# The second feed-forward's routing logits, made experts by tokens and turned back

**Trace summary.** How to read it: one execution, slowest core, us unless ns; L and a number is a source line. 1 busy time by engine, 2 the same in 40 slices (tenths; PEclk the granted TensorE clock), 3 DMA queues, 4 the chain that set the end, 5 groups by cost and what they waited for, 6 DMA issues and landing times.

```text
span 3102.7 us, 38070 instructions
## 1 busy us (share of the span) xinstructions
PE 2788.7 (90%) x13772; PEld 1502.6 (48%) x13772; DVE 1774.2 (57%) x3723; ACT 1292.9 (42%) x2681; POOL 1526.5 (49%) x943
## 2 busy tenths in 40 slices
PE   4668989988998889988868999999899999999998
PEld 2455555655555534433335555555545454444443
DVE  5899999999999742222246666665433434222222
ACT  4557577675765401110126666767612220111111
POOL 5999999999999512211135555554300000111212
PEclk7669999999998989999989999999999999999999
DMA  5444545545545579999930000002034223999997
GB/s 183 147 165 154 192 167 165 195 164 176 174 161 179 184 259 359 347 341 337 331 107 1 28 28 28 28 29 74 28 115 171 97 85 87 307 345 345 342 353 213
DMA packets 198957, 557.80 MB, mean 180 GB/s; under 512 B 24880, under 2 KB 26800, under 8 KB 198256
## 3 DMA queue, kind: packets, MB, share of 16 engines
q1 hardware_dynamic: 180624, 513.27, 48.0%
q0 software_dynamic: 17088, 40.90, 5.8%
q10 hardware_dynamic: 1056, 1.18, 0.1%
HBM read 479.50 MB, written 75.79 MB: 179 GB/s over the span
## 4 chain that ended last, share of the span: by engine, by line
PE 42%; DMA 8%; DVE 4%; SPq 4%; ACT 3%; POOL 2%; issue 2%; POOLq 0%; DVEq 0%; ACTq 0%
PE bank L1099 7%; PE bank L998 5%; PE bank L1019 5%; PE bank L1146 4%; DMA arena<-in_w_up 4%; PE bank L1203 3%; PE bank L1033 3%; DMA out<-arena 3%; PE bank L1125 3%; PE bank L1180 3%; PE bank L1168 2%; SPq L2037 2%; ACT arena L1717 2%; POOL arena L1892 2%; PE bank L1192 1%
## 5 line engine op out<-in xcount | busy, mean ns | idle before, releaser
L1796 POOL TENSOR_TENSOR arena<-arena 128x1024 f32<-128x1024 f32 x256 | 605.3, 2365 | 7.1 <-PE bank L970 4.0
L1654 ACT ACTIVATE bank<-arena 128x512 f32<-128x512 f32 x512 | 346.3, 689 | 316.8 <-DVE arena L1292 198.6
L1892 POOL TENSOR_TENSOR arena<-arena 128x2048 f32<-128x2048 f32 (+3 forms) x128 | 296.6, 2320 | 285.8 <-DVE arena L1522 285.8
L970 PE MATMUL bank<-arena 128*128 128x128 f32 x2048 | 308.5, 304 | 137.8 <-POOL arena L1802 137.6
L970 PEld LDWEIGHTS bank<-arena 128*128 128x128 f32 x2048 | 262.4, 157 | 223.9 <-POOL arena L1802 176.8
L1717 ACT ACTIVATE arena<-arena 128x256 f32<-128x256 f32 (+3 forms) x512 | 285.9, 561 | 189.6 <-DVE arena L1513 159.2
L1802 POOL TENSOR_TENSOR arena<-arena 128x512 f32<-128x512 f32 x256 | 333.3, 1302 | 19.8 <-DVE arena L1292 19.8
L1099 PE MATMUL bank<-arena 128*64 128x352 f32 x2048 | 333.5, 481 | 0.0
L1292 DVE TENSOR_TENSOR_SCAN arena<-bank,arena 128x512 f32<-128x512 f32 x256 | 310.9, 1214 | 25.5 <-POOL arena L1796 19.4
L1292 DVE TENSOR_TENSOR_SCAN bank<-bank,arena 128x512 f32<-128x512 f32 x256 | 308.5, 1205 | 0.0
L1019 PE MATMUL bank<-arena 128*128 128x512 f32 x640 | 288.3, 593 | 9.1 <-ACT arena L1673 9.1
(11 more groups left out here) (139 smaller groups left out, 4130.9 us busy)
## 6 DMA issues: line engine op xcount, KB each, us to landing
arena<-scratch_bc SPq DMA_DIRECT2D x128, 1024.0 KB, 5.4
arena<-in_w_gate SPq DMA_DIRECT2D x128, 704.0 KB
arena<-in_w_up SPq DMA_DIRECT2D x128, 704.0 KB
arena<-in_w_down SPq DMA_DIRECT2D x128, 512.0 KB
arena<-in_w_down SPq DMA_DIRECT2D x128, 192.0 KB
scratch_x<-arena SPq DMA_DIRECT2D x16, 1024.0 KB, 4.6
scratch_xn<-arena SPq DMA_DIRECT2D x15, 1024.0 KB, 4.2
arena<-scratch_x SPq DMA_DIRECT2D x44, 256.0 KB, 6.0
```

The lines of the kernel that those rows point to most:

```text
L970: i = nc.tensor.matmul(y[:, t * P:(t + 1) * P], w[:, n, t * P:(t + 1) * P], p.ident, is_transpose=True, start=False, stop=g == GROUPS - 1 ...
L1654: nc.scalar.activation(bank[p.da_bank(k, n)][:, :], block_of(p.dt, b, c), ACT.Exp, scale=p.alog[:, c, state:state + 1]).then_inc(*p.decaye ...
L1796: nc.gpsimd.tensor_tensor(out=p.hb[k % HB], in0=over(block_of(p.dtx, b, c), 1, NG), in1=p.bc[k // 2 % NBC][:, 0], op=ALU.mult).then_inc(*p ...
L1892: nc.gpsimd.tensor_tensor(out=own, in0=own, in1=over(p.rden[:, k % 2, :], 2, width), op=ALU.mult).then_inc(*p.divided.up(k))
```

**Old kernel.**

| what | us |
|---|---|
| median of 3 runs | 3107.45 (3102.59 to 3108.86) |
| profiled execution, time | 3104.51 |
| profiled execution, span | 3102.7 |
| PE (TensorE matmul) busy | 2788.7 (90%) |
| VectorE / ScalarE / GpSimd busy | 1774.2 / 1292.9 / 1526.5 |
| second feed-forward's routing front, about | 2240 to 2630 of the span |
| its expert stage, about | 2630 to the end |

**Computes.**

```python
logits = x @ gate_w.T                      # [tokens, 64 experts]; x: layer-normed [tokens, 512]
scores = softmax(logits, axis=-1)
topk_w, topk_i = top_k(scores, 6)
# each sequence, each expert: its first 64 tokens, SwiGLU, weighted sum back to the tokens
shared = silu(x @ sw_gate) * (x @ sw_up) @ sw_down
return y + shared
```

**Modification.** In m = 1 the logits are made the other way round: the gate's weights are stationary (64 columns), the normed tokens move (512 columns), channel chunks 0 and 1 go to output partitions 0 to 63 and chunks 2 and 3 to partitions 64 to 127 (`gate_wide`). ScalarE copies the 128x512 bank to memory (`wide_out`), and `gate` multiplies each 128x128 tile of it with `twin`, two 64x64 identities stacked, which adds the halves and turns the tokens back onto the partitions. The copy's memory is the first gather buffer's. `fold`, in both feed-forwards, turns the masks of two quads, now side by side, with four 128x128 transposes in place of eight matmuls. In the plan one shared unit moves from behind `route_exp` to between `wide_out` and `gate`; the first quad has both, the last neither.

```diff
@@ front_plan
-        plan += [("route_max", m, q), ("route_exp", m, q)] + units.spend(1) + some_picks()
+        plan += [("route_max", m, q), ("route_exp", m, q)] + units.spend(int(q == 0)) + some_picks()
@@
-            plan += some_picks() + units.spend(1) + [("gate", m, q + 1), ("logit", m, q + 1)]
+            plan += some_picks() + units.spend(1) + [("gate_wide", m, q + 1), ("wide_out", m, q + 1)]
             ready.add(q + 1)
+            plan += units.spend(int(q + 1 not in BARE)) + [("gate", m, q + 1), ("logit", m, q + 1)]
@@ batch_steps (tail of the attention)
-        add(5, [("gate", m, q)], [("logit", m, q)])
+        add(5, [("gate_wide", m, q)], [("wide_out", m, q)])
+        add(6, [("gate", m, q)], [("logit", m, q)])
@@ route_memory
-        f["mask"] = [sb.cut([QT, E]) for _ in range(2)]
+        f["masks"] = sb.cut([QT, 2 * E])
+        f["mask"] = [f["masks"][:, :, h * E:(h + 1) * E] for h in range(2)]
@@ gather_memory
+        self.ff[m]["wide"] = self.ff[m]["xe"][0][:, 0:BANK]
@@ gate, TensorE
+        if m == 1:
+            PE.wait_ge(p.twin_set)
+            PE.wait_ge(ring.taken_by["act"], "gate_wide", m, q)
+            for t in range(QT):
+                i = nc.tensor.matmul(logits[:, t, :], p.ff[m]["wide"][:, t * P:(t + 1) * P], p.twin, start=True, stop=True)
+            i.then_inc(*ring.made.up("gate", m, q))
+            return
@@ TensorE
+    def gate_wide(m, q):
+
+        f = ("F", m, q)
+        ring = p.ring_of(f)
+        xnT, gw, out = p.ff_xnT[m][q], p.ff[m]["gw"], bank[ring.bank("gate_wide", m, q)]
+        PE.wait_bank(ring, "gate_wide", m, q)
+        PE.wait_ge(p.gate_w, m)
+        PE.wait_ge(ring.taken_by["act"], "turn", f, HC - 1)
+        for c in range(HC // 2):
+            for h in range(2):
+                n = h * HC // 2 + c
+                i = nc.tensor.matmul(out[h * E:(h + 1) * E, :], gw[:, n, :], xnT[:, n, :],
+                                     start=c == 0, stop=c == HC // 2 - 1)
+        i.then_inc(*ring.made.up("gate_wide", m, q))
@@ fold, TensorE
-        for h in range(2):
-            for t in range(QT):
-                x = nc.tensor.matmul(out[h * E:(h + 1) * E, t * P:(t + 1) * P], f["mask"][h][:, t, :], p.ident,
-                                     start=True, stop=True)
+        for t in range(QT):
+            x = nc.tensor.transpose(out[:, t * P:(t + 1) * P], f["masks"][:, t, :], p.ident)
@@ ScalarE
+    def wide_out(m, q):
+        ring = p.ring_of(("F", m, q))
+        A.wait_ge(ring.made, "gate_wide", m, q)
+        if q > 0:
+            A.wait_ge(p.ring_of(("F", m, q - 1)).made, "gate", m, q - 1)
+        nc.scalar.copy(p.ff[m]["wide"], bank[ring.bank("gate_wide", m, q)][:, :]).then_inc(
+            *ring.taken_by["act"].up("gate_wide", m, q))
@@ GpSimd, constants
+        nc.gpsimd.tensor_tensor(out=p.twin, in0=p.ident[:, 0:E], in1=p.ident[:, E:], op=ALU.add).then_inc(
+            *p.twin_set.up())
```

More of the change, by code:

```diff
@@ L89 @@
 NORMED_EARLY = ("F", 1, 0)
+BARE = ()
 RING_W, RING_X, RING_Y = (6, 5), (3, 3), (2, 3)
@@ L595, in memory @@
     def memory(self, sb):
-        self.ident, self.half = sb.cut([P]), sb.cut([8])
+        self.ident, self.half, self.twin = sb.cut([P]), sb.cut([8]), sb.cut([E])
         start = sb.at
@@ L751, in semaphores @@
         sig = self.counter
-        made_by = {"turn": "turn", "bc": "bc", "dtr": "dtr", "dt": "dt", "gate": "gate", "sg": "sg", "su": "su",
+        made_by = {"turn": "turn", "bc": "bc", "dtr": "dtr", "dt": "dt", "gate": "gate", "gate_wide": "gate_wide", "sg": "sg", "su": "su",
                    "sd": "sd", "fold": "fold", "merge": "merge", "lists": "lists", "xturn": "xturn", "down": "down",
@@ L756, in semaphores @@
         taken_by = {"turned": ("turn", "act"), "bc_out": ("bc", "act"), "dtr_out": ("dtr", "act"),
-                    "dt_out": ("dt", "act"), "logit": ("gate", "act"), "silu": ("sg", "act"), "hid": ("su", "dve"),
+                    "dt_out": ("dt", "act"), "logit": ("gate", "act"), "wide_out": ("gate_wide", "act"), "silu": ("sg", "act"), "hid": ("su", "dve"),
                     "so": ("sd", "dve"), "folded": ("fold", "dve"), "merge": ("merge", "dve"), "lists": ("lists", "dve"),
@@ L775, in semaphores @@
         self.consts_set = Signal(self, "consts_set", [(i,) for i in range(2)])
+        self.twin_set = Signal(self, "twin_set", [()])
         self.summed_up = sig("stats_made", "stats")
@@ L1207, in tensor_engine @@
     work = {"constants": constants, "barrier": barrier, "turn": turn, "bc": bc, "dtr": dtr, "dt": dt, "sum": y_sum,
-            "gate": gate, "sg": shared_gate, "su": shared_up, "sd": shared_down, "fold": fold, "merge": merge,
+            "gate": gate, "gate_wide": gate_wide, "sg": shared_gate, "su": shared_up, "sd": shared_down, "fold": fold, "merge": merge,
             "lists": lists, "xturn": x_turn, "up": expert_up, "flip": flip, "down": expert_down,
@@ L1743, in scalar_engine @@
             "dt_out": dt_out, "soft_exp": soft_exp, "soft_ln": soft_ln, "decay_w": decay_w, "scan": decay,
-            "logit": logit, "silu": silu, "route_exp": route_exp, "up": expert_gate, "flip": flipped, "scale": scale,
+            "logit": logit, "wide_out": wide_out, "silu": silu, "route_exp": route_exp, "up": expert_gate, "flip": flipped, "scale": scale,
             "mask": exped, "pcopy": probs_flipped, "weighed": weighed}
```

**Effect.** New time over old: 0.9966, so close to no change.

The kernel after took 3094.95 us, median of 17 runs (3087.09 to 3113.73); the kernel before, run beside it, 3104.18 us (3099.26 to 3116.44, 17 runs). The two medians lie 9.2 us apart. The ratio estimated from all the runs is 0.9966, with a 95% interval of 0.9952 to 0.9979: about 10.6 us less (6.5 to 14.9) of 3104.

The account below looks back on a forecast made before the run. TensorE was taken to bound the second feed-forward's routing front; 7 us from gates, 4 from folds and about 1 from the first feed-forward's last fold make 12 us, less 2 us for new waits: 3097.5 us, between 3090 and 3106.

Parts of the forecast that it names:

- the rival: Theory B of the experiments: the gain comes from the plan's new spacing, whatever the products cost; no chance given.
- TensorE bounds the front, so what leaves it leaves the time: Second feed-forward's routing front: TensorE busy in all 50 us of 2300 to 2350, so work removed there saves time.
- The halves run together, 1.75 us for the wide product, 0.9 for turning back, 1.0 us saved a quad: Second feed-forward's gates: 3.7 us each becomes about 1.75 plus 0.9 us, saving 7 us over seven quads.
- Nothing gained in the first quad, since no unit covers the copy: First quad, at the attention's tail: ScalarE copy uncovered, so its gate's saving was counted as nothing.
- A fold saves 1.0 us, four times: Second feed-forward's folds: 1.6 us each becomes 0.55, saving 4 us, plus about 1 us at the first feed-forward's last fold.
- 2 us of new waits, in the last quad above all: Taken off the saving: last quad has one shared unit less between its gate and the last fold.
- The expert stage shifts and doesn't stretch: Expert stage after the front: begins earlier by what the front saves, its weight stream released by its own first products.
- The other side, new waits of 2.5 us a quad: Shortened spacing behind `route_exp` and the extra bank: TensorE waits in seven quads, 17 us, ending near 3113 us.
- The 12 us: Total forecast saving before waits: 7 us from gates, 4 us from folds, about 1 us from the first feed-forward's last fold.

**Why the prediction came out right, and where its steps were off.**

The main cause is TensorE instruction time taken out of a stretch in which TensorE has next to no idle time. From the attention's last values product to the second feed-forward's first expert product, the front, the kernel took 393.65 us before and 384.49 us after. 1.7 us of the latter are one product at a lowered clock; without them the front is 382.8 us, 10.85 less than before. Read from the start of one product to the start of the next, the eight gates took 28.8 us of TensorE's time before and 21.8 after, the four folds 6.0 and 1.9: 11.1 us. A wait for DMA was 0.1 us shorter, and the other products of the front took 0.4 us more.

Shown by experiment (each front is given without the 1.7 us where the clock fell): with the old fold put back the front took 387.0 us; with the new fold alone and the old gate 389.0; and with the change's plan kept but the four chunk products sent one after the other through one column half, 398.4 us. That last kernel was no faster than before (ratio 1.0010, 0.9998 to 1.0022). So the rival, that the plan's new spacing brings the gain, falls, and the gate's gain comes from the two halves working at once.

Point by point, of the forecast 3097.5 us against 3107.45, 10 us less (measured: 0.9966, 10.6 us less, 6.5 to 14.9):

- *TensorE bounds the front, so what leaves it leaves the time.* Right. It was busy in all 50 us of 2300 to 2350 before and after. "Never rests" was too strong: in the front TensorE waited 2.45 us behind a DMA and 1.40 us for VectorE ahead of the first expert product, and after the change it still did (2.31 and 1.40).
- *The halves run together, 1.75 us for the wide product, 0.9 for turning back, 1.0 us saved a quad.* Right in mechanism, a little too large. The parts measured 1.86 and 0.84 us, and the gate of before 3.61 by starts, where the forecast had used 3.7, its busy time: 0.9 us saved. A passage from full-width products to the 64-column ones or back cost some 0.1 us: the full-width neighbour ahead took 3.53 us and the one behind 3.54, in place of 3.43. The Trainium skill, "TensorEngine Tiling (Array Packing)", section "Key Properties", says that tiles work independently and that a change of tiling mode drains the engine. The trace agrees on the first, with 1.87 us on two halves against 3.57 on one for the same four matmuls; the 0.1 us at a passage fits the second, though no row shows a drain as such.
- *Nothing gained in the first quad, since no unit covers the copy.* Wrong. The plan puts one of the attention's output products between the two parts, 3.54 us long, and the copy takes 0.59; this gate fell from 3.62 us to 1.87 + 0.83. It is the eighth saving of 0.9 us, and it made up for the other seven being smaller than forecast.
- *A fold saves 1.0 us, four times.* Right for the products themselves: 1.51 to 0.44 us, 4.1 us in all. In the last fold of the first feed-forward, also forecast with 1 us, the step from its start to VectorE's next operation fell from 1.59 to 0.66 us, and from the fold's start to the first expert product of that feed-forward the kernel took 42.19 us before and 41.08 after, 1.1 us less. Whether that reached the end is open: the stretch behind it moves by up to 8 us between executions.
  These are that fold's rows, timeline of PE before and after; the first expert product behind it starts at 1123.39 and at 1122.38:

```profile
1081.20 1.55 PE L1050 MATMUL bank<-arena 128*64 128x128 f32 x16 [2.40 <-DVE arena L1381]
```

```profile
1081.30 0.63 PE L1079 MATMUL bank<-arena 128*128 128x128 f32 x4 [2.40 <-DVE arena L1409]
```

- *2 us of new waits, in the last quad above all.* Wrong in kind. TensorE had no idle time between the last gate and the last fold. What did appear is another loss of nearly that size: behind a DMA wait that was there before as well (2.45 us before, 2.31 after), one product took 5.23 us in place of 3.54. The same drop also came with the old gate and the new fold alone, so the new gate isn't what brings it. It came in all four traces of kernels with the new fold and in neither of the two with the old fold, so it may belong to the fold; one trace of each kernel leaves that open.
- *The expert stage shifts and doesn't stretch.* Right: 471.7 us before, 472.1 after, and 471.4 to 471.9 in the four experiments, whether it began early or late.
- *The other side, new waits of 2.5 us a quad.* Didn't come. What was close to it is the copy: with the shared unit put back where it had been, TensorE waited 0.69 us for the copy in seven quads, and the front took 388.7 us at full clock, so it kept 5.0 us of the 10.85 (the whole kernel: 0.9981, 0.9970 to 0.9993). About half of the change's gain hangs on the moved unit.

That the saving was forecast within 1 us of the measured one is in part luck. The 12 us came out, 10.85 in the front at full clock and 1.1 at the last fold of the first feed-forward, but only because the first quad's 0.9 us, which was counted as nothing, made up for seven savings that were each 0.1 us too large. The 2 us taken off for waits had their like in the 1.7 us of the clock, which is another cause. If that drop comes with the new fold, the front's gain is 9.2 us and not 10.85, of which the fold's share is 2.5 us over the new gate alone.

**What to carry to other kernels.**

Where one side of a float32 product has 64 columns, as here, make it the stationary side, split the contraction over the two column halves, and let a product with two stacked identities sum the halves and turn them back: here 3.6 us became 2.7, and on one column half it became 4.6. The Trainium skill, "TensorEngine Tiling (Array Packing)", section "When to Use Tiling", lists the swap of the two sides, with the array split into two column tiles, for a side of 64 columns; the trace agrees that it pays, with those numbers. Put independent work between the two steps, and read a saving of 0.1% in the stretch where it acts, since ten runs of the whole kernel didn't show it: with the new fold alone the ratio was 0.9989, with an interval that reaches 1.0003.

**What the hardware showed that was not expected.**

The clock's fall after nearly equal gaps. In the fifth quad TensorE waits about 2.5 us for a bank. VectorE frees it by taking out a shared product, and VectorE itself waits there for a DMA, as the last entry of its group before shows (window 2150 to 2620):

```profile
L1330 DVE TENSOR_TENSOR arena<-arena,bank 128x512 f32<-128x512 f32 x16 | 10.4, 684 | 49.7 <-PE bank L1039 46.6 <-DMA arena<-scratch_x 3.1
```

Rows of the kernel before at this wait, timeline of PE and windows:

```profile
2460.30 3.70 PE L998 MATMUL bank<-arena 128*128 128x512 f32 x8 [2.45 <-DVE arena L1330]
2463.84 3.60 PE L1019 MATMUL bank<-arena 128*128 128x512 f32 x8
```

```profile
2460.00:2466.00 6.00, 5.70 (x14) 2.59 (x15) 3.05 (x7) 0.60 (x1) 0.00 (x0) 1.00 0.12 44
```

The kernel after, the same:

```profile
2458.27 5.40 PE L1028 MATMUL bank<-arena 128*128 128x512 f32 x8 [2.31 <-DVE arena L1358]
2463.50 3.60 PE L1049 MATMUL bank<-arena 128*128 128x512 f32 x8
```

```profile
2458.00:2464.00 6.00, 5.73 (x10) 2.47 (x11) 3.02 (x7) 0.30 (x1) 0.00 (x0) 0.72 0.12 44
```

The granted clock is 1.00 before and 0.72 on average over the 6 us after: part of them ran at 1.2 GHz in place of 2.4. The gap of 2.45 us was followed by full clock and that of 2.31 by the lower one. In the experiments, a gap of 2.11 us (the change with the old fold) left the clock full, and gaps of 2.59 (the old gate with the new fold), 2.55 (one column half) and 2.59 us (the unit put back behind `route_exp`) were followed by the lower one, each with 0.72 over the same 6 us. The gap of 2.31 us lies between two that left the clock full. So the length of the gap alone doesn't decide it. The new gate doesn't either, as the old gate with the new fold had the drop and the new gate with the old fold had none. What the four traces with the drop share is the new fold; no row shows how it would bring the drop about, and with one trace of each kernel chance isn't ruled out. The Trainium skill, "TensorE: Matmul & The Clock Gate", Part 1, says that the monitor behind the clock runs freely beside the work, so that the same kernel meets it at another phase in another run; these six traces would fit that as well, but no kernel was profiled twice to tell the two apart.

The other is the turning back on one column half, 64 rows with a 64x64 identity, which took 1.04 us for eight records, while 128 rows and two stacked identities took 0.83: fewer rows were not cheaper there. The record shows where that comes from. In two of the eight quads the product ahead also has 64 rows. Timeline of PE with one column half:

```profile
2389.79 1.13 PE L1066 MATMUL bank<-arena 64*128 64x512 f32 x4
2390.76 1.00 PE L992 MATMUL bank<-arena 64*128 64x64 f32 x8
2391.69 3.70 PE L1025 MATMUL bank<-arena 128*128 128x512 f32 x8
```

The same place in the change, also behind a product with 64 rows:

```profile
2389.77 1.10 PE L992 MATMUL bank<-arena 128*128 128x64 f32 x8
```

There the 64 rows took 0.93 us, and the 128 rows 0.94 (the next product of the change starts at 2390.71). In the other six quads the product ahead has 128 rows, and there the 64-row form took 0.09 to 0.21 us more. So these rows put the extra time on the passage from 128 rows to 64, not on the product itself.
